# A recommendation tower on eight cores: the first block in two halves, the second block's products on GpSimd

## The chip, the cores and the metric

The kernel runs as one program on the 8 NeuronCores of one Trainium2 chip. Each core takes 64 of the 512 samples, and the cores do not exchange anything. The metric is the device time of one execution in microseconds (us), as the slowest core gives it. The engines are called PE (matrix products, TensorE), DVE (VectorE), ACT (ScalarE), POOL (GpSimd) and SP (which here only issues transfers). A quoted time counts from the start of the core's span unless it is a duration.

## The reference

For each of 512 samples, 64 embedding rows of 16 numbers are fetched from 64 tables (`e`, 512 x 64 x 16). Three layers then follow, each with 128 output maps; `x` starts as `e`:

```python
for W, b in ((W0, b0), (W1, b1), (W2, b2)):
    z = einsum('bhd,bfd->bhfd', x, e)             # every pair (map h, field f), per sample and embedding column
    x = einsum('oc,bcd->bod', W, z.reshape(B, h * f, d)) + b
    outs.append(x.sum(axis=2))
h = concatenate(outs + [dense_ctx], axis=1)       # 3 * 128 + 16 numbers for each sample
y = relu(relu(h @ W_top1 + b_top1) @ W_top2 + b_top2) @ W_top3
```

All is float32.

## The kernel before, in words

**Blocks and chunks.** A core's 64 samples form 4 blocks of 16. A block has 256 columns (sample times embedding column) and two chunks of 128 columns. So there are 8 chunks.

**Fetching a block.** POOL issues 8 indirect transfers (`gather`, L273), each bringing 128 embedding rows. For block 0, PE multiplies the rows by 0/1 matrices (`select_x0`, L742: 24 matmuls into six PSUM banks), which places every field on the partitions where layer 1 wants it (`x0h`, `x0f`); ACT copies the banks out (L597). Blocks 1 to 3 go by way of DRAM: SP stores the rows (`store_x0`, L370) and loads them back spread out (`spread_x0`, L374 and L380).

**Layer 1.** The symmetric pairs of fields make 18 tiles in 5 groups (four of four full-row tiles, one of two "pair" tiles). A group's products `x0h * x0f` are made by DVE in blocks 0 and 1 (L464, pair group L468) and by POOL in blocks 2 and 3 (L306), the pair group always by DVE. PE contracts a group into `l1_ps` (L641) with the weights `w0`, which DVE first folds (16 additions, L444) from two loads. A ring of three buffers holds the products. ACT and DVE then split the result into a high and a low part (`store_x1`, `low_x1`).

**Layer 2.** It is 16 "quads" for each chunk, 128 in all. Quad `n` multiplies `x1` with the weights of 4 fields into one of 5 PSUM banks `z_ps`; bank `n % 5` must be drained before quad `n + 5`. Quads 0 to 15 use the raw fp32 weights (L656), which come in four loads (`load_raw`, L362). All later quads use a high and a low half of the weights in three matmuls (L667, L668, L671). The halves are made in 8 slices: the high ones on ACT (L554), the low ones on DVE (slices 0 and 1, L522) and POOL (the rest, L280). A quad is drained in one of two ways: DVE multiplies and sums (`sum_quad`, 4 instructions, L494), or ACT scales (`scale_quad`, 4 instructions, L582) and DVE adds the bank to a running sum two quads later (`add_quad`, L505 or L508). When a chunk is summed, four small additions close it (`make_x2`, on POOL: L320, L313, L315, L324); PE then multiplies the result with the masked rows (`make_gram`, L694), in the chunk after at its quads 9 and 12.

**What sets the order.** Each engine's program is a list in the order in which the code was written, and semaphores are the only ties between the engines. Most engines run a loop over the quad number `n`, and tables say at which `n` a piece of other work stands: `L1_AT` (PE contracts a group), `PRODUCT_AHEAD` and `POOL_PRODUCTS_AT` (who makes products when), `SLICE_AT` (POOL's low slices), `FINISH_AT` (`make_x2`), `GRAM_AT`, `X1_AFTER`, `TURN_X0_AT`. An engine that waits holds everything behind it in its list. SP works its transfers off in program order; each raw-weight load waits there until the one before has landed. PE waits in `quad(n)` for the drain of quad `n - 5`:

```python
if n >= Z_BANKS:
    if by_act(n - Z_BANKS):
        pe.wait_ge(scaled_added, act_quads(n - Z_BANKS + 1))
    else:
        pe.wait_ge(dve_summed, dve_terms(n - Z_BANKS + 1))
```

After quad 127 comes the tail: last sums, last gram, layer 3 (L703) and the three dense layers.

## Time and profile before

| what | value |
|---|---|
| median of 3 runs | 197.19 us (197.01 to 198.92) |
| the profiled execution | 197.57 us |
| span of its slowest core (core 5) | 195.8 us; the cores lie between 189.6 and 195.8 us |
| PE busy | 176.2 us, 90% of the span |
| DVE / ACT / POOL busy | 136.6 / 108.2 / 90.3 us (70% / 55% / 46%) |
| chain that ended last, by engine | PE 49%, DVE 16%, DMA 11%, POOL 9%, ACT 7%, issue 6% |

The profile is of one execution on its slowest core. The busy shares are means over the whole span; the chain of waits follows back from the last instruction to whatever released each step, and so tells which engine or transfer set the time in which stretch. "PEclk" is the granted clock of PE as a share of its full speed: at 1.00 the level is 2.4 GHz, at 0.50 it is 1.2 GHz.

### The profile page before, as it was taken

How to read it: one execution, taken by the hardware profiler on the slowest of the kernel's cores; microseconds unless marked ns; L12 is line 12 of the kernel's file. 1: busy time of each engine (PE TensorE's matmuls, PEld its weight loads, DVE VectorE, ACT ScalarE, POOL GpSimd, SP SyncE). 2: the span in 40 equal slices, each digit the busy share in tenths (PEclk: the TensorE clock that was granted, in tenths of full speed). 3: DMA queues.
4: the chain of work that ended last, by engine and by line, in shares of the span. 5: the costliest groups of instructions: out<-in, count | busy, mean ns of one | idle time of the engine just before them, and what ended most of it. 6: DMA issues, size and time to landing. Idle time of an engine off the chain costs nothing.

```text
span 195.8 us, 3246 instructions; the slowest of 8 cores (189.6 to 195.8 us)
## 1 busy us (share of the span) xinstructions
PE 176.2 (90%) x1028; PEld 135.4 (69%) x1028; DVE 136.6 (70%) x353; ACT 108.2 (55%) x355; POOL 90.3 (46%) x100
## 2 busy tenths in 40 slices
PE   0997998995999993999998999999998999997984
PEld 0997985433687762777886777788665667676974
DVE  0115689978889889065889897879979989468000
ACT  2300675574245695066576967756697796481011
POOL 2862879875569979990089068006004003002000
PEclk9999999998899999589999999999999999998597
DMA  5992656395085079829106200000000000000000
GB/s 53 282 298 98 224 194 172 100 218 117 27 186 137 2 250 277 352 55 241 51 2 204 71 3 0 2 0 0 3 2 0 0 0 5 0 3 0 3 0 2
DMA packets 6449, 17.78 MB, mean 91 GB/s; under 512 B 1166, under 2 KB 3215, under 8 KB 5152
## 3 DMA queue, kind: packets, MB, share of 16 engines
q1 hardware_dynamic: 5408, 17.32, 30.7%
q0 software_dynamic: 1024, 0.26, 1.6%
q8 instruction: 8, 0.13, 0.3%
q14 instruction: 9, 0.07, 0.1%
HBM read 17.18 MB, written 0.39 MB: 90 GB/s over the span
## 4 chain that ended last, share of the span: by engine, by line
PE 49%; DVE 16%; DMA 11%; POOL 9%; ACT 7%; issue 6%; SPq 1%; DVEq 0%; ACTq 0%; POOLq 0%
PE l_ps L641 10%; PE z_ps L667 9%; PE z_ps L671 7%; PE z_ps L668 7%; DVE sums_dve L494 7%; DVE sums_act L508 5%; DMA emb<-in_table,table_rows 4%; POOL emb L273 4%; DMA x0f<-x0f_dram 4%; PE z_ps L703 3%; ACT z_ps L582 3%; PE g_ps L694 3%; PE z_ps L742 2%; PE l_ps L703 2%; DMA x0f_dram<-emb 2%
## 5 line engine op out<-in xcount | busy, mean ns | idle before, releaser
L582 ACT ACTIVATE z_ps<-z_ps,x0t 128x128 f32<-128x128 f32 x304 | 82.3, 365 | 48.1 <-PE z_ps L671 40.3
L494 DVE SCALAR_TENSOR_TENSOR sums_dve<-z_ps,x0t,sums_dve 128x128 f32<-128x128 f32 x192 | 53.8, 342 | 14.8 <-PE z_ps L671 13.8
L667 PE MATMUL z_ps<-w_high,x_high 128*128 128x512 f32 x112 | 50.2, 448 | 3.2 <-DVE sums_act L508 3.2
L508 DVE TENSOR_TENSOR sums_act<-z_ps,sums_act 128x512 f32<-128x512 f32 x68 | 46.6, 685 | 8.1 <-ACT z_ps L582 6.7
L668 PE MATMUL z_ps<-w_low,x_high 128*128 128x512 f32 x112 | 44.4, 397 | 0.0
L671 PE MATMUL z_ps<-w_high,x_low 128*128 128x512 f32 x112 | 44.3, 396 | 0.0
L641 PE MATMUL l_ps<-prod,w 128*128 128x256 f32 x144 | 37.1, 407 | 4.7 <-POOL prod L306 2.8
L273 POOL DMA_INDIRECT emb<-in_table,table_rows x32 | 32.0, 999 | 15.4 <-issue 6.4
L641 PEld LDWEIGHTS l_ps<-prod,w 128*128 128x128 f32 x144 | 29.0, 203 | 11.1 <-issue 6.4
L667 PEld LDWEIGHTS z_ps<-w_high,x_high 128*128 128x128 f32 x112 | 21.4, 191 | 14.0 <-DVE sums_act L508 8.3
L671 PEld LDWEIGHTS z_ps<-w_high,x_low 128*128 128x128 f32 x112 | 21.3, 190 | 5.1 <-DVE x_low L476 0.2
L668 PEld LDWEIGHTS z_ps<-w_low,x_high 128*128 128x128 f32 x112 | 21.4, 191 | 3.2
L306 POOL TENSOR_TENSOR prod<-x0h,x0f 128x512 f32<-128x512 f32 (+1 forms) x20 | 20.9, 1079 | 0.0
L280 POOL TENSOR_TENSOR w_low<-w,w_high 128x1024 fp32r<-128x1024 f32 x6 | 16.2, 2711 | 6.4 <-DVE prod L464 5.9
L320 POOL TENSOR_TENSOR sums_dve<-sums_dve 128x128 f32<-128x128 f32 x7 | 3.1, 450 | 29.2 <-DVE sums_dve L494 29.2
L747 PE MATMUL g_ps<-consts 128*128 128x128 f32 x84 | 11.8, 312 | 4.9 <-DMA consts<-in_consts 4.9
L656 PE MATMUL z_ps<-w,x 128*128 128x512 f32 x32 | 14.6, 605 | 0.8 <-ACT x L571 0.6
L464 DVE TENSOR_TENSOR prod<-x0h,x0f 128x512 f32<-128x512 f32 (+1 forms) x20 | 10.9, 596 | 6.0 <-ACT x0f L597 3.4
L747 PEld LDWEIGHTS g_ps<-consts 128*128 128x128 f32 x84 | 11.6, 227 | 4.9 <-DMA consts<-in_consts 4.9
L331 POOL TENSOR_SCALAR x0d<-x0t,consts 128x128 f32<-128x128 f32 x8 | 5.2, 660 | 21.0 <-ACT x0t L562 21.0
L313 POOL TENSOR_TENSOR sums_act<-sums_act 128x256 f32<-128x256 f32 x8 | 6.0, 750 | 15.1 <-DVE sums_act L508 14.7
L656 PEld LDWEIGHTS z_ps<-w,x 128*128 128x128 f32 x32 | 6.2, 199 | 8.5 <-issue 4.1
(65 smaller groups left out, 132.7 us busy)
## 6 DMA issues: line engine op xcount, KB each, us to landing
w<-in_w SPq DMA_DIRECT2D x8, 1024.0 KB, 8.8
...
prod<-in_w_second SPq DMA_DIRECT2D x1, 1024.0 KB, 11.5
...
emb<-in_table,table_rows POOLq DMA_INDIRECT x32, 7.0
...
```

The lines of the kernel that those rows point to most:

```text
L273: nc.gpsimd.indirect_dma_start(out=emb[:, q, :], out_offset=None, in_=ins["table"], in_offset=bass.IndirectOffsetOnAxis(ap=table_rows[:, q ...
L280: nc.gpsimd.tensor_tensor(weight_slice(w1_low, n), weight_slice(w1_raw, n), weight_slice(w1_high, n).bitcast(F32), ALU.subtract).then_inc( ...
L306: made = nc.gpsimd.tensor_tensor(prod_tiles(g, slice(0, P), s, count), left_tiles(g.c, i, count), right_tiles(g.c, j, step, count), ALU.mult)
L494: nc.vector.scalar_tensor_tensor(total, quad_bank(n)[:, f * MAPS:(f + 1) * MAPS], scale_of(n, f), total if term >= first + 2 else bias1[:, ...
L508: nc.vector.tensor_tensor(total, quad_bank(n), total, ALU.add).then_inc(scaled_added, 1)
L582: made = nc.scalar.mul(term, term, scale_of(n, f))
L641: mm = nc.tensor.matmul(l1_ps[:, 0:COLS], w0[:, L1_TILES.index(t), :], prod[:, g.buf, s * COLS:(s + 1) * COLS], start=g.first and s == 0, ...
L656: nc.tensor.matmul(quad_bank(n), x1[:, chunk], quad_weights(w1_raw, n), start=True, stop=True).then_inc(quad_done, 1)
L667: nc.tensor.matmul(quad_bank(n), high, quad_weights(w1_high, n), start=True, stop=False)
L668: nc.tensor.matmul(quad_bank(n), high, quad_weights(w1_low, n), start=False, stop=False)
L671: nc.tensor.matmul(quad_bank(n), low, quad_weights(w1_high, n), start=False, stop=True).then_inc(quad_done, 1)
L747: nc.tensor.matmul(t_ps, ident, ident, start=True, stop=True)
```

## The change

Block 0 is worked in two halves of 8 samples. Its 8 gathers bring one half each by fours, the selection takes a half's rows by two row groups of 64 partitions (matmuls of 64 rows by 64 columns, each pair of them on the upper and the lower rows), and layer 1 of block 0 becomes two "units" of 128 columns: the first stands ahead of quad 0, the second is spread over quads 0 to 9. The turned copies, `store_x1` and `low_x1` go by units too. Block 1's four full-row product groups move from DVE to POOL, and the closing additions of chunk 0 from POOL to DVE. The gathers of blocks 0, 1 and 2 stand in a row on POOL, with the low slices 3 and 4 behind them; slices 0 to 2 are DVE's, inside its loop; 5 to 7 are POOL's, without their former waits for DVE's products. The raw-weight loads all begin once both loads of `w0` have landed. The second load of `w0` has another place (in `x0f`'s buffer for block 1). Line numbers of the changed code are higher by 20 to 60; where a row below shows them, the words say what they are.

On POOL, from the end of the first gathers to the products of block 2's first group, the list was this (L280 low slices, L331 masks, L320 to L324 the closing additions of chunk 0):

```order
L273 DMA emb<-in_table,table_rows 128x16 x8
L331 TENSOR_SCALAR x0d<-x0t,consts 128x2x64 [waits x0t_ready]
L331 TENSOR_SCALAR x0d<-x0t,consts 128x2x64
L280 TENSOR_TENSOR w_low<-w,w_high 128x1024 [waits w_high_ready,prod_ready] x3
L331 TENSOR_SCALAR x0d<-x0t,consts 128x2x64 [waits x0t_ready]
L331 TENSOR_SCALAR x0d<-x0t,consts 128x2x64
L320 TENSOR_TENSOR sums_dve<-sums_dve 128x128 [waits dve_summed]
L313 TENSOR_TENSOR sums_act<-sums_act 128x256 [waits scaled_added]
L315 TENSOR_TENSOR sums_act<-sums_act 128x128 [waits act_folded]
L324 TENSOR_TENSOR x2t<-sums_dve,sums_act 128x128 [waits act_folded,chunk_summed]
```

In the changed kernel the same stretch is this (L303 low slices, L352 masks, L327 products; the first product row of block 2 is the last row):

```order
L327 TENSOR_TENSOR prod<-x0h,x0f 128x512 [waits prod_used,x0f_in1_1]
L327 TENSOR_TENSOR prod<-x0h,x0f 128x512
L327 TENSOR_TENSOR prod<-x0h,x0f 128x512 [waits prod_used]
L327 TENSOR_TENSOR prod<-x0h,x0f 128x512
L327 TENSOR_TENSOR prod<-x0h,x0f 128x512 [waits prod_used,x0h_in1_1]
L327 TENSOR_TENSOR prod<-x0h,x0f 128x256 x2
L352 TENSOR_SCALAR x0d<-x0t,consts 128x2x64 [waits x0t_ready]
L352 TENSOR_SCALAR x0d<-x0t,consts 128x2x64
L303 TENSOR_TENSOR w_low<-w,w_high 128x1024 [waits w_high_ready] x3
L327 TENSOR_TENSOR prod<-x0h,x0f 128x256 [waits prod_used,x0f_in2_0,x0h_in2_0]
```

Seven product instructions (and three of the first group, ahead of these) have come in before the three slices, the closing additions have gone, and the slices have lost their wait for `prod_ready`.

On DVE, around quad 20, the changed list is this (L518 `sum_quad`, L529 and L532 `add_quad`, L490 the pair products of block 1, L537 and L539 the two foldings and L544 and L547 the two additions that close chunk 0):

```order
L532 TENSOR_TENSOR sums_act<-z_ps,sums_act 128x512 [waits scaled_added,scaled_ready]
L518 SCALAR_TENSOR_TENSOR sums_dve<-z_ps,x0t,sums_dve 128x128 [waits dve_summed,quad_done]
L518 SCALAR_TENSOR_TENSOR sums_dve<-z_ps,x0t,sums_dve 128x128 [waits dve_summed] x3
L490 TENSOR_TENSOR prod<-x0h,x0f 64x256 [waits x0f_in1_1,x0f_in1_0,x0h_in1_1,x0h_in1_0,prod_used]
L490 TENSOR_TENSOR prod<-x0h,x0f 64x256 x3
L537 TENSOR_TENSOR sums_act<-sums_act 128x256 [waits scaled_added]
L539 TENSOR_TENSOR sums_act<-sums_act 128x128 [waits act_folded]
L544 TENSOR_TENSOR sums_dve<-sums_dve 128x128 [waits dve_summed]
L547 TENSOR_TENSOR x2t<-sums_dve,sums_act 128x128 [waits chunk_summed,act_folded]
L532 TENSOR_TENSOR sums_act<-z_ps,sums_act 128x512 [waits scaled_added,scaled_ready] x3
```

Before, the pair products stood alone between two `add_quad`; now eight instructions whose operands all lie in SBUF stand in a row there, with the additions of quads 19, 21 and 22 behind them.

The diff, cut to its core:

```diff
-ACT_QUADS_AT = {0: [6, 7, 9, 10, 12, 13, 15], NCHUNKS - 1: [1, 2, 4, 5, 7, 8, 10, 11, 13]}
+ACT_QUADS_AT = {0: [4, 6, 7, 9, 10, 12, 13, 15], 1: [1, 2, 3, 5, 6, 7, 9, 10, 11, 13, 14], NCHUNKS - 1: [1, 2, 4, 5, 7, 8, 10, 11, 13]}
-L1_AT = [[14, 16, 19, 22, 26], [5, 10, 16, 22, 27], [3, 9, 15, 21, 27]]
-PRODUCT_AHEAD, POOL_PRODUCTS_AT = [5, 7, 7], [None, None, [0, 2, 7, 12], [0, 2, 7, 12]]
+L1_AT = {1: [4, 6, 7, 8, 9], 2: [18, 20, 22, 24, 26], 3: [37, 42, 48, 54, 59], 4: [67, 73, 79, 85, 91]}
+PRODUCTS_AT = {1: [1, 3, 4, 5, 6], 2: [12, 13, 14, 15, 20], 3: [23, 32, 39, 44, 52], 4: [62, 66, 71, 76, 84]}
+SELECT_AT, TURN_SECOND_AT = 1, 3
+FINISH_AT, GRAM_AT, DVE_X2 = 4, (9, 12), (0,)
-RAW_PIECES, SPLIT_SLICES, DVE_SLICES = 4, 8, 2
-SLICE_AT = {12: (4, 7), 15: (5, 8), 18: (6, 9), 22: (7, 10)}
+RAW_PIECES, SPLIT_SLICES, DVE_SLICES = 4, 8, 3
+EARLY_HIGH, HIGH_AT = 2, {1: 2, 2: 3, 4: 4, 5: 5, 8: 6, 11: 7}
+DVE_SLICE_AT = {12: 0, 13: 1, 15: 2}
+EARLY_LOW, SLICE_AT = (3, 4), {20: 5, 21: 6, 22: 7}
-        self.by_pool = c >= 2 and all(i != PAIR for i, _ in self.tiles)
+        self.by_pool = self.c >= 1 and all(i != PAIR for i, _ in self.tiles)
-WARM_UP = 42
+WARM_UP, FOLD_AHEAD = 22, 2
...
-            for q in range(LOOKUPS):
-                gather(0, q)
-            pool.wait_ge(gathered[0], 16 * LOOKUPS)
-            for q in range(LOOKUPS, 2 * LOOKUPS):
-                gather(1, q)
-            pool.wait_ge(prod_ready, NGROUPS)
-            for n in range(DVE_SLICES, SPLIT_SLICES // 2):
-                weights_low(n)
-            for q in range(2 * LOOKUPS, 3 * LOOKUPS):
-                gather(2, q)
+            for u in range(CHUNKS):
+                for q in range(u * HALF_LOOKUPS, (u + 1) * HALF_LOOKUPS):
+                    gather(gathered_half[u], q)
+            pool.wait_ge(gathered_half[1], 16 * HALF_LOOKUPS)
+            for c in (1, 2):
+                for q in range(c * LOOKUPS, (c + 1) * LOOKUPS):
+                    gather(gathered[c], q)
+            for n in EARLY_LOW:
+                weights_low(n)
...
-            ahead = {QUADS + 5 + q: (3, 3 * LOOKUPS + q) for q in range(LOOKUPS)}
+            ahead = {BLOCK_QUADS + 5 + q: 3 * LOOKUPS + q for q in range(LOOKUPS)}
                 if n in SLICE_AT:
-                    pool.wait_ge(prod_ready, SLICE_AT[n][1])
-                    weights_low(SLICE_AT[n][0])
+                    weights_low(SLICE_AT[n])
...
+                if c == 1:
+                    sp.wait_ge(w0_folded, N_SECOND)
-            load_raw(0)
-            sp.wait_ge(gathered[0], 16 * LOOKUPS)
-            for n in range(1, RAW_PIECES):
-                if n > 1:
+            sp.wait_ge(w0_in, 16 * 2)
+            for n in range(RAW_PIECES):
+                if n:
                     sp.wait_ge(raw_in[n - 1], 16)
                 load_raw(n)
...
+                if n in DVE_SLICE_AT:
+                    weights_low(DVE_SLICE_AT[n])
+                if n >= QUADS and n % QUADS == FINISH_AT and chunk_of(n) - 1 in DVE_X2:
+                    fold_act(chunk_of(n) - 1)
+                    finish_x2(chunk_of(n) - 1)
...
+            def select_x0(u, pair):
+                rows = emb[:, half_lookups(u), :].rearrange("p q d -> p (q d)")
+                for t, (kind, tile) in enumerate(X0_BANKS[pair]):
+                    for s in range(2):
+                        part = slice(s * HALF, (s + 1) * HALF)
+                        tiles, at = (sel_h, s * NI0 + tile) if kind == "h" else (sel_f, s * NJ + tile)
+                        mm = nc.tensor.matmul(x0_ps[u][pair][:, s, t * HALF:(t + 1) * HALF], tiles[part, at * P:(at + 1) * P], rows[part],
+                                              start=True, stop=True)
+                mm.then_inc(x0_spread, 1)
+            pe.wait_ge(gathered_half[0], 16 * HALF_LOOKUPS)
+            select_x0(0, 0)
+            select_x0(0, 1)
+            turn_half(0)
             for g in GROUPS[:NGROUPS]:
                 contract(g)
+            pe.wait_ge(gathered_half[1], 16 * HALF_LOOKUPS)
+            pe.wait_ge(x0t_ready, 1)
+            select_x0(1, 0)
             for n in range(NQUADS):
+                if n == SELECT_AT:
+                    pe.wait_ge(x0_copied, N_COPIES + len(X0_COPIES[0]))
+                    select_x0(1, 1)
+                if n == TURN_SECOND_AT:
+                    pe.wait_ge(x0_copied, 2 * N_COPIES)
+                    turn_half(1)
                 if n in GROUP_AT:
                     contract(GROUP_AT[n])
```

## Rows read from the trace of the kernel before

**Rows 1.** The cores' spans and mean granted TensorE clock.

```profile
core 5: 195.8 us, clock 0.951
```

**Rows 2.** The chain of waits, in order of time: start us, us, what.

```profile
12.72 5.09 DMA emb<-in_table,table_rows
17.95 4.70 PE z_ps L742 x40
...
37.67 7.03 DMA x0f<-x0f_dram
```

**Rows 3.** PE's timeline: start, us, line, operation, operands, count, [idle before <-releaser].

```profile
23.49 7.93 PE L641 MATMUL l_ps<-prod,w 128*128 128x256 f32 x36
31.99 8.42 PE L656 MATMUL z_ps<-w,x 128*128 128x512 f32 x19 [0.56 <-ACT x L571]
```

**Rows 4.** DVE's timeline from 12 to 29 us, same columns.

```profile
13.68 4.04 DVE L444 TENSOR_TENSOR w<-w,prod 64x128 f32<-64x128 f32 x16 [8.03 <-DMA prod<-in_w_second]
...
21.53 3.44 DVE L464 TENSOR_TENSOR prod<-x0h,x0f 128x512 f32<-128x512 f32 x6 [0.39 <-ACT x0f L597]
...
27.15 1.73 DVE L468 TENSOR_TENSOR prod<-x0h,x0f 64x256 f32<-64x256 f32 x4 [0.36 <-PE l_ps L641]
```

**Rows 5.** SP's own timeline, the raw-weight loads 1 to 3.

```profile
17.83 13.09 SPq L362 DMA_DIRECT2D w<-in_w  x3
```

**Rows 6.** The raw-weight loads as a source line: issue to landing.

```profile
DMA to landing us min/median/max: 5.4/6.4/14.6
```

**Rows 7.** DMA issues: operands, queue, KB each, median us to landing.

```profile
prod<-in_w_second SPq DMA_DIRECT2D x1, 1024.0 KB, 11.5
```

**Rows 8.** PE's timeline from 44 to 76 us.

```profile
46.71 3.48 PE L641 MATMUL l_ps<-prod,w 128*128 128x256 f32 x8 [1.97 <-DVE prod L464]
...
51.91 1.89 PE L641 MATMUL l_ps<-prod,w 128*128 128x256 f32 x8
...
58.24 0.39 PE L667 MATMUL z_ps<-w_high,x_high 128*128 128x512 f32 x1
...
70.58 0.42 PE L667 MATMUL z_ps<-w_high,x_high 128*128 128x512 f32 x1
```

**Rows 9.** PE's timeline around 78 us, and the last quad.

```profile
78.54 3.75 PE L641 MATMUL l_ps<-prod,w 128*128 128x256 f32 x8 [2.77 <-POOL prod L306]
...
84.61 0.40 PE L667 MATMUL z_ps<-w_high,x_high 128*128 128x512 f32 x1
...
175.78 0.39 PE L667 MATMUL z_ps<-w_high,x_high 128*128 128x512 f32 x1
```

**Rows 10.** POOL's timeline: low slices, masks, product groups.

```profile
28.96 3.38 POOL L280 TENSOR_TENSOR w_low<-w,w_high 128x1024 fp32r<-128x1024 f32 x1 [0.48 <-DVE prod L468]
...
57.60 2.40 POOL L280 TENSOR_TENSOR w_low<-w,w_high 128x1024 fp32r<-128x1024 f32 x1 [1.55 <-DVE prod L464]
59.99 1.18 POOL L331 TENSOR_SCALAR x0d<-x0t,consts 128x128 f32<-128x128 f32 x2
...
75.77 5.07 POOL L306 TENSOR_TENSOR prod<-x0h,x0f 128x256 f32<-128x256 f32 x5
```

**Rows 11.** DVE's timeline, two low slices and one pair product.

```profile
28.91 4.51 DVE L522 TENSOR_TENSOR w_low<-w,w_high 128x1024 fp32r<-128x1024 f32 x2
...
60.19 2.56 DVE L468 TENSOR_TENSOR prod<-x0h,x0f 64x256 f32<-64x256 f32 x4
```

**Rows 12.** The two low slices of DVE as a source line.

```profile
L522 DVE TENSOR_TENSOR w_low<-w,w_high x2: 1225/2298/3371, 28.9 to 30.0; 128x1024 fp32r<-128x1024 f32 x2
```

**Rows 13.** Stretches: from:to, length, busy (instructions) of PE, PEld, DVE, ACT, POOL, PEclk, DMA.

```profile
47.00:50.40 3.40, 3.40 (x9) 2.69 (x8) 3.29 (x9) 0.00 (x0) 0.92 (x1) 0.50 0.08 19
...
80.00:84.50 4.50, 4.50 (x12) 3.58 (x11) 0.00 (x0) 0.83 (x4) 4.28 (x7) 0.50 0.64 247
```

**Rows 14.** PE's timeline, small matmuls of the tail.

```profile
179.90 0.42 PE L694 MATMUL g_ps<-x0d,x2t 32*128 32x130 f32 x2 [1.41 <-DVE x2t L516]
179.91 0.44 PE L694 MATMUL z_ps<-x0d,x2t 32*128 32x130 f32 x2
```

More of the change, by code:

```diff
@@ L23 @@
 NBLOCKS = BATCH // SAMPLES
+NUNITS = NBLOCKS + 1
 COLS = SAMPLES * EMBED
@@ L28 @@
 CHUNK_SAMPLES = P // EMBED
+HALF_LOOKUPS = CHUNK_SAMPLES // 2
 PAIR_COLS = 2 * (FIELDS + 1)
@@ L89, in groups_by, with unit_of @@
+def unit_of(n):
+    k = n // QUADS
+    return k if k < CHUNKS else k // CHUNKS + 1
+GROUPS = [Group(u, x) for u in range(NUNITS) for x in range(NGROUPS)]
+GROUP_AT = {L1_AT[g.u][g.x]: g for g in GROUPS if g.u}
+PRODUCT_AT = {PRODUCTS_AT[g.u][g.x]: g for g in GROUPS if g.u and not g.by_pool}
+POOL_PRODUCT_AT = {PRODUCTS_AT[g.u][g.x]: g for g in GROUPS if g.by_pool}
 def groups_by(pool, end):
     return sum(g.by_pool == pool for g in GROUPS[:end])
-X1_AT = {(c - 1) * BLOCK_QUADS + L1_AT[c - 1][-1] + X1_AFTER: c for c in range(1, NBLOCKS)}
+X1_AT = {L1_AT[u][-1] + X1_AFTER[u]: u for u in range(1, NUNITS)}
@@ L259, in dlrm_tower, with prod_tiles, left_tiles, right_tiles @@
         x0f_tiles = x0f[:, :, :].rearrange("p e (n k) -> p e n k", k=COLS)
-        def prod_tiles(g, rows, first, count):
-            return prod[rows, g.buf, first * COLS:(first + count) * COLS].rearrange("p (n k) -> p n k", k=COLS)
-        def left_tiles(c, i, count):
-            return x0h_tiles[:, c % 2, i, :].unsqueeze(1).to_broadcast([P, count, COLS])
-        def right_tiles(c, j, step, count):
-            return x0f_tiles[:, c % 2, j:j + (count - 1) * step + 1:step, :]
+        def prod_tiles(g, first, count):
+            return prod[:, g.buf, first * COLS:(first + count) * COLS].rearrange("p (n k) -> p n k", k=COLS)[:, :, g.cols]
+        def left_tiles(g, i, count):
+            rows = x0h_tiles[:, g.c % 2, i, g.cols]
+            return rows.unsqueeze(1).to_broadcast([P, count, g.cols.stop - g.cols.start])
+        def right_tiles(g, j, step, count):
+            return x0f_tiles[:, g.c % 2, j:j + (count - 1) * step + 1:step, g.cols]
         @block.gpsimd
         def _(pool):
-            def gather(c, q):
+            def gather(done, q):
                 nc.gpsimd.indirect_dma_start(
@@ L633, in contract @@
             def contract(g):
-                if g.first and g.c:
-                    pe.wait_ge(x1_low_ready, g.c)
+                if g.first and g.u:
+                    pe.wait_ge(x1_low_ready, g.u)
+                if g.u == 0:
+                    pe.wait_ge(w0_folded, sum(i != PAIR for i, _ in L1_TILES[:4 * (g.x + 1)]))
                 if g.by_pool:
```

200 lines of the change are left out of this document (109 added, 91 removed).

## The prediction

> **What bounds the kernel now.** I read the spans first: core 5 is the slowest, 195.8 us [rows 1]. The profiled execution took 197.57 us, 1.77 outside the span; the median, 197.19, is 0.38 below it. So I work on core 5 and scale by one rule: from quad 39 (84.61) to the last quad (175.78) are 91.2 us, and from there to the end of the span 20.0 [rows 9, 1]. The change hardly touches what lies behind quad 39, so
>
> time = 197.2 + (new start of quad 39 - 84.6).
>
> Next the chain of waits up to there. It is no steady PE: the last gather of block 0 (12.72 plus 5.09), the selection (4.70 and some), layer 1 of block 0, the first quad at 31.99, a wait for block 1's rows that come back from DRAM by 44.70 (37.67 plus 7.03), and a wait for POOL's first product group of block 2 [rows 2, 3, 9]. The reader is to see in PE's timeline its two holes: 1.97 us ahead of 46.71, 2.77 ahead of 78.54 [rows 8, 9]. Behind each the granted clock is 0.50, that is the 1.2 GHz level: in 47.0 to 50.4, and still in 80.0 to 84.5 [rows 13].
>
> A third view matters: DVE and POOL side by side. DVE's two low slices are alike; the first took 1225 ns and the second 3371 [rows 12]. DVE started at 28.91 and POOL its own low slice at 28.96. That slice took 3.38 [rows 10, 11], against 2.40 for the one at 57.60, when DVE had none [rows 10]. It waited for DVE's first (to 30.1), ran its 2.2 to 32.34; DVE's second, due at 30.1, ended 1.1 later, at 33.4. So an instruction of DVE with both operands in SBUF and one of POOL do not run together: each waits for the other's whole instruction, in turns.
>
> **The start.** Half a block needs four gathers. Their pitch is about 1.2, so the fourth is issued near 7.9 and, with the 5.09 of the last one, lands at 12.95 instead of 17.81 [rows 2]. The selection's 24 matmuls become 24 of 64 columns per half, 12 in each of two steps. Full-row records took 0.117 (4.70 over 40) [rows 2]; matmuls on different row groups overlapped at 179.90 and 179.91, four of them in 0.43 [rows 14], 0.055 for a record. A step of 24 records takes 1.3 by the latter, 2.8 by the former; I take 1.3, since these too alternate between row groups.
>
> DVE then binds: `w0_second` lands at 13.65 (2.12 plus 11.5) [rows 7]; 12 of 16 foldings ahead of the first product are 3.0 of 4.04 [rows 4]; the other four 1.0. Unit 0's products have half the columns: six instructions of 512 took 3.44 and four of 256 took 1.73 [rows 4], so six of 256 are about 2.0 and eight of 128 some 1.6, a little over half each: 3.6. Unit 0's products end at 21.3, PE contracts the last group by 21.8, selects for the second half (1.3), and starts quad 0 at 23.3 instead of 31.99 [rows 3]: **8.7 earlier**.
>
> **What comes early and finds its input late.** The raw weights now start only when `w0` is in, 13.65, and each waits for the one before; at 5.4 to 6.4 each [rows 6] they land near 19.5, 25.8, 31.9 and 37.9. Before, 1 to 3 were issued in a row of 13.09 from 17.83 [rows 5]. Quads 0 to 17 then run from 23.3 to 46.3: 16 at 0.86 (19 records in 8.42, two for a quad [rows 3]) and 2 at 0.69 are 15.1, unit 1's contraction at half its 7.93 [rows 3] 3.9, the second selection 1.6, and 2.4 for waits on the third raw piece and the low slices. The stores of block 1 stand behind the raw loads on SP. With raw load 3 issued about 1.2 later than before, its rows land near 45.9 instead of 44.7 [rows 2]. Only then can POOL make block 1's first group (three instructions, 2.63 of the five that took 5.07 [rows 10]), and DVE's low slice 2 takes 1.1 of that in turns: the group is ready at 49.7. PE stands from 46.3 to 49.8, 3.5 instead of 1.97, and of the 8.7 some 5 are left (quad 18 at 51.5 against 55.0).
>
> **Where the change turns.** From 49.8 PE does a group, three quads and a group: 6.3, by the same piece from 51.91 to 58.24 [rows 8]. DVE sums quad 20 and (1.0 for its four instructions) reaches its eight SBUF-only instructions at 57.2 as well: four pair products, 1.73 alone [rows 4], and four closing additions of chunk 0, about 1.0. POOL is busy throughout: its groups 1 to 3 to 57.2 (four groups, at 5.07 for two, less the first's 2.63: 7.5), masks 1.18, three low slices at 2.40, then block 2's first group, 2.63 [rows 10]. Its slices had waits for DVE's products and have none now. Beside the masks the pair products took 2.56 [rows 11], not 1.73. The four additions then fall behind one POOL instruction each, in turns. **Lower bound:** masks and pairs overlap, and three additions wait for a slice each, one for a product (0.73): closing ends at 68.3. **Upper bound:** all of both lists one after the other: 57.2 + 1.18 + 7.2 + 2.63 + 2.7 = 70.9. Of the two I take the middle, 69.6, since nothing in the rows tells which of the pair products meet a slice. Behind them on DVE stands the addition of quad 19 (0.69), and quad 24 needs its bank. Without this PE would be at quad 24 at 61.3 (quad 20 ends at 56.1; two groups 3.1, three quads 2.1); it now starts at 70.3: **a new stall of 9.0 us**. ACT, which drains other banks, and the gram of chunk 0 wait with it.
>
> Quads 24 to 31 are 5.5, the last group 0.9, two grams 0.8, and I add 2.5 for the lower clock, which after a hole of 2.77 cost some 3 us [rows 13]. Quad 32 starts at 80.0 instead of 70.58 [rows 8]. From there to quad 39 it was 14.0, with 2.77 of a hole and some 3 of low clock that fall away, since POOL makes block 2's first groups during the stall: 8.2. Quad 39 is at 88.2, and the time 197.2 + 3.6: **I forecast 200.8.** By the bounds (68.3 or 70.9, the clock 0 to 5) this case runs from 197.0 to 204.6; both ends together are unlikely, and I give it 198 to 203.
>
> Costed at nothing: fewer warm-up matmuls (PE waits for the rows behind them anyway; if it starts at 1.2 GHz for it, the first steps grow by 1 to 2 us ahead of DVE's foldings, which hide it); ACT's high slices inside its loop (POOL needs the last only at 58; raw quads do not use them); gathers of block 3 at quads 37 to 44, whose first use I put at 114.5 against PE's 116; without that 1.5 us of cover it is a stall of the same size.
>
> The trace's turn-taking has its rule: the Trainium skill, "SBUF — State Buffer", section "Who interferes with whom", says that a DVE instruction with two SBUF inputs contends with a GpSimd instruction that reads SBUF, that the pair of ports is locked for the whole instruction, and that the order of issue decides who blocks. By that rule the stall stands, and our 1225 and 3371 ns agree with it; without it the forecast would be the first rival's.
>
> **Rivals.**
> (a) *DVE is not held*: it gets its eight instructions through in 2.7 (to 59.9), because POOL is late or idle there, as when its groups wait for the ring of three product buffers. Its place is DVE at quad 20, its price the 9.0 us and the 2.5 of clock. It decides at 61: if the addition of quad 19 is done by then, PE never stops. Quad 32 is at 68.5, quad 39 at 76.7, the time **189.3** (188 to 191). For it: DVE's pair at 60.19 lost only 0.8 beside masks and short additions [rows 11]. Against: 7.2 us of slices without a gate in the list. Chance 0.22.
> (b) *Half the stall*: DVE gets two instructions in for each of POOL's, or comes before the slices have begun. Quad 24 near 66, with the low clock cost halved: 191 to 197.5. For it: instructions that are ready back to back might slip in. Against: the one meeting of long instructions shown alternates [rows 10 to 12]. Chance 0.15.
> (c) *The start does less than it says*: selection steps at 2.8 and rows landing at 15. Quad 0 is 3 later, but quads 4 to 15 wait for raw weights anyway; 1 to 3 reach block 1's groups, and with the stall the time is 202 to 206. Chance 0.08.
>
> On (c): the Trainium skill, "TensorEngine Tiling (Array Packing)", section "Key Properties", says that changing the tiling mode drains TensorE. It would add little here, with some eight changes of mode: the full gram of four matmuls took 0.43 with its change included, which agrees; the sums stand without it.
>
> The forecast has 0.55.
>
> **Range and chances.** From 189 to 204: half of (a), nearly all of (b) and of the forecast, half of (c): 0.11 + 0.15 + 0.52 + 0.04 = 0.82. The likeliest case alone: 198 to 203. One per cent, about what a measurement here tells from no change, is 195.2 to 199.2. Faster: (a) 0.22 and half of (b): 0.29. Same: half of (b) and the lower end of the forecast, 0.17. Slower: 0.54.
>
> **What would show it.** Right: first quad near 23.3; the group ahead of quad 18 at 49.8 with a hole of 3 to 4 before it and POOL's product as releaser; DVE's four closing additions 1 to 3 us apart between POOL's slices; PE idle from 61 to about 70, released by the addition to `sums_act`; no hole near 78; clock 0.50 after the long hole. Wrong: if the additions take 0.3 each, the lock is not at work there and the time is near 189; if the first quad is later than 26, the start is mis-sized; if the last 91.2 us grow, the products of blocks 2 and 3 or the late gathers have become late.

## The result and the profile after

The changed kernel took 227.62 us (median of 4 runs, 226.74 to 228.67) against 197.1 for the kernel before in the same comparison: a ratio of 1.155, 95% interval 1.144 to 1.165. The forecast was 200.8, the range 189 to 204. "Slower" was right, though some 17 of the 30.5 us, the distance between the dies below, come from a step that the prediction did not have; the time lies 23.6 us above the range.

The spans say at once that the two dies take different times. The profiled execution (226.74):

```profile
core 1: 224.9 us, clock 0.893
...
core 4: 200.4 us, clock 0.951
core 5: 203.4 us, clock 0.944
...
die 0 (median of its cores): 218.9 us, clock 0.903
die 1 (median of its cores): 202.1 us, clock 0.947
```

The cores of die 1 end 1 to 4.5 us behind where the prediction put the kernel (its span would have been 199.4). Those of die 0 are some 17 us later, and core 1 sets the time. In all six executions of this comparison the cores of die 0 lay between 213 and 227; those of die 1 lay between 200 and 208 in three of them and reached 221 in the others. Before, the medians of the two dies were 194.0 and 190.9. Most kernels below have, like this one, one die that is longer at a lower clock, so a time without an interval is the median of all executions.

Starts of some quads by PE's timeline, predicted and on three cores:

| | predicted | core 4 | core 5 | core 1 |
|---|---|---|---|---|
| quad 0 | 23.3 | 23.6 | 24.0 | **46.5** |
| quad 18 | 51.5 | 50.5 | 54.9 | 77.9 |
| quad 24 | 70.3 | 72.5 | 73.9 | 95.8 |
| quad 39 | 88.2 | 91.0 | 91.7 | 114.3 |
| quad 127 | 179.4 | 181.5 | 183.3 | 205.6 |
| end of span | 199.4 | 200.4 | 203.4 | 224.9 |

On core 1, 23.2 us of the 25.5 too many at the end are there at quad 0, 3.2 come by quad 18; nothing after that matters.

**The start on die 0.** PE's timeline of core 0, same columns as [rows 3]:

```profile
23.79 1.55 PE L794 MATMUL g_ps<-emb,gram 64*128 64x64 f32 x24
25.27 1.12 PE L713 MATMUL z_ps<-w,x 128*128 128x512 f32 x2
42.33 2.83 PE L794 MATMUL g_ps<-emb,gram 64*128 64x64 f32 x24 [15.93 <-ACT x0f L597]
```

ACT's timeline of the same core:

```profile
24.57 0.31 ACT L626 ACTIVATE x_high<-x 128x128 fp32r<-128x128 f32 x1
41.40 0.38 ACT L597 ACTIVATE x0h<-g_ps 128x256 f32<-128x256 f32 x1 [16.52 <-remote]
```

DVE's, whose first sum waits for quad 0:

```profile
41.55 0.61 DVE L518 SCALAR_TENSOR_TENSOR sums_dve<-z_ps,x0t,bias 128x128 f32<-128x128 f32 x2 [16.28 <-remote]
```

And POOL's, the first and the last of the 16 gathers of blocks 1 and 2:

```profile
18.50 0.94 POOL L296 DMA_INDIRECT emb<-in_table,table_rows  x1 [5.18 <-DMA emb<-in_table,table_rows]
...
37.26 0.94 POOL L296 DMA_INDIRECT emb<-in_table,table_rows  x1 [0.30 <-issue]
```

PE selects for the second half at 23.79 and starts quad 0 at 25.27, two us after the forecast. The profile has the selection's matmuls over at 25.3 (it records their starts and models their ends), but ACT, which only waits for them, copies their result at 41.40, and PE's next selection waits for that copy. On core 4 the same wait of ACT is 0.79. The releaser that the profile gives ACT and DVE, "remote", is no engine of this core, and the cores exchange nothing. The trace has the signal of that selection at 41.38 and the one of quad 0, over by 26.4, at 41.42. What ended 3.2 before is POOL's row of gathers, at 38.2. On core 1 the same happens one step sooner; its chain of waits (start, us, what):

```profile
6.50 15.58 another core or an unknown queue
22.98 15.50 another core or an unknown queue
```

There ACT stands until 22.11 and again until 38.50; the last gather ended at 34.2. ACT's first copy is at 14.9 to 15.4 on the other cores, so some 7 us of the first wait are too many; it ends in the middle of the row, and PE is slow there too (the 48 matmuls of the first half's selection start between 13.0 and 19.4, on core 4 between 13.4 and 16.1). The second wait is the hold. So on each of these four cores one signal of PE reaches ACT only 2.9 to 4.5 us after the row of gathers has ended. No core of die 1 shows it in this execution, with the same row.

**Quad 24.** PE's timeline of core 5:

```profile
24.00 1.13 PE L713 MATMUL z_ps<-w,x 128*128 128x512 f32 x2
...
40.30 1.80 PE L698 MATMUL l_ps<-prod,w 128*128 128x128 f32 x8 [4.04 <-DVE prod L486]
...
62.61 1.89 PE L698 MATMUL l_ps<-prod,w 128*128 128x256 f32 x8
73.89 0.80 PE L724 MATMUL z_ps<-w_high,x_high 128*128 128x512 f32 x1 [9.38 <-DVE sums_act L532]
```

DVE's timeline of core 5 (L486 unit 1's products, L490 pair products, L537 to L547 the closing of chunk 0, L532 `add_quad`):

```profile
34.06 6.19 DVE L486 TENSOR_TENSOR prod<-x0h,x0f 128x256 f32<-128x256 f32 x3
...
60.16 8.39 DVE L490 TENSOR_TENSOR prod<-x0h,x0f 64x256 f32<-64x256 f32 x4
68.59 1.38 DVE L537 TENSOR_TENSOR sums_act<-sums_act 128x256 f32<-128x256 f32 x1
70.00 0.69 DVE L539 TENSOR_TENSOR sums_act<-sums_act 128x128 f32<-128x128 f32 x1
70.61 1.34 DVE L544 TENSOR_TENSOR sums_dve<-sums_dve 128x128 f32<-128x128 f32 x1
72.06 1.17 DVE L547 TENSOR_TENSOR x2t<-sums_dve,sums_act 128x128 f32<-128x128 f32 x1
73.15 2.27 DVE L532 TENSOR_TENSOR sums_act<-z_ps,sums_act 128x512 f32<-128x512 f32 x3
```

POOL's timeline of core 5 (L303 low slices, L327 products):

```profile
34.56 4.66 POOL L303 TENSOR_TENSOR w_low<-w,w_high 128x1024 fp32r<-128x1024 f32 x2
...
60.08 7.33 POOL L303 TENSOR_TENSOR w_low<-w,w_high 128x1024 fp32r<-128x1024 f32 x3
67.37 5.71 POOL L327 TENSOR_TENSOR prod<-x0h,x0f 128x256 f32<-128x256 f32 x5
```

This is the stall that was forecast. The four pair products, 1.73 alone [rows 4], take 8.39 beside POOL's three slices, the four closing steps 4.6 beside its products, and PE stands for 9.38 (forecast: 9.0), released by `add_quad`. The same meeting is there once more, unforecast: DVE's last three products of unit 1 take 6.19 beside slices 3 and 4, and PE stands 4.04.

### The profile page after: what moved, and what is told of

It is laid out like the page before. It is cut to its first block, busy times and chain, and to the rows that moved or that the text cites. A ratio compares the mean times of both kernels' runs of the same rounds, so it can differ in the third digit from the quotient of the medians.

```text
span 224.9 us, 3384 instructions; the slowest of 8 cores (200.4 to 224.9 us)
## 1 busy us (share of the span) xinstructions
PE 178.8 (79%) x1079; PEld 135.6 (60%) x1079; DVE 146.1 (65%) x357; ACT 111.9 (50%) x370; POOL 93.4 (42%) x105
## 4 chain that ended last, share of the span: by engine, by line
PE 42%; DVE 21%; another core or an unknown queue 14%; issue 8%; DMA 6%; ACT 5%; POOL 2%; SPq 1%; DVEq 0%; ACTq 0%; POOLq 0%
PE l_ps L698 10%; PE z_ps L724 8%; DVE sums_dve L518 6%; PE z_ps L728 6%; PE z_ps L725 6%; DVE prod L490 5%; DVE sums_act L532 4%; DVE prod L486 3%; PE z_ps L713 3%; PE z_ps L759 2%; ACT z_ps L633 2%; PE g_ps L750 2%; PE l_ps L759 2%; DMA emb<-in_table,table_rows 2%
## 5 line engine op out<-in xcount | busy, mean ns | idle before, releaser
L633 ACT ACTIVATE z_ps<-z_ps,x0t 128x128 f32<-128x128 f32 x312 | 85.1, 363 | 56.2 <-PE z_ps L728 45.7
L724 PE MATMUL z_ps<-w_high,x_high 128*128 128x512 f32 x112 | 50.5, 451 | 12.3 <-DVE sums_act L532 12.2
L518 DVE SCALAR_TENSOR_TENSOR sums_dve<-z_ps,x0t,sums_dve 128x128 f32<-128x128 f32 x184 | 51.9, 342 | 12.3 <-PE z_ps L728 9.1
L698 PE MATMUL l_ps<-prod,w 128*128 128x256 f32 (+1 forms) x180 | 39.0, 366 | 21.7 <-DVE prod L486 18.0
L532 DVE TENSOR_TENSOR sums_act<-z_ps,sums_act 128x512 f32<-128x512 f32 x70 | 47.9, 685 | 11.9 <-ACT z_ps L633 9.6
L698 PEld LDWEIGHTS l_ps<-prod,w 128*128 128x128 f32 x180 | 32.4, 213 | 29.5 <-issue 24.2
L327 POOL TENSOR_TENSOR prod<-x0h,x0f 128x512 f32<-128x512 f32 (+1 forms) x30 | 31.6, 1084 | 22.1 <-PE l_ps L698 13.3
L296 POOL DMA_INDIRECT emb<-in_table,table_rows x32 | 30.9, 967 | 14.0 <-issue 7.2
L486 DVE TENSOR_TENSOR prod<-x0h,x0f 128x256 f32<-128x256 f32 (+1 forms) x20 | 10.2, 572 | 21.6 <-ACT x0f L597 14.1
L303 POOL TENSOR_TENSOR w_low<-w,w_high 128x1024 fp32r<-128x1024 f32 x5 | 12.1, 2435 | 16.9 <-ACT w_high L590 16.9
L713 PE MATMUL z_ps<-w,x 128*128 128x512 f32 x32 | 17.1, 659 | 0.0
L490 DVE TENSOR_TENSOR prod<-x0h,x0f 64x256 f32<-64x256 f32 (+1 forms) x20 | 15.7, 786 | 1.1 <-PE l_ps L698 0.8
L334 POOL TENSOR_TENSOR sums_act<-sums_act 128x256 f32<-128x256 f32 x7 | 5.1, 729 | 15.2 <-DVE sums_act L532 14.9
L807 PE MATMUL g_ps<-consts 128*128 128x128 f32 x44 | 7.4, 350 | 4.6 <-DMA consts<-in_consts 4.6
L807 PEld LDWEIGHTS g_ps<-consts 128*128 128x128 f32 x44 | 7.2, 263 | 4.6 <-DMA consts<-in_consts 4.6
L597 ACT ACTIVATE x0f<-z_ps 128x512 f32<-128x512 f32 x2 | 1.2, 594 | 15.5 <-remote 15.5
```

The source lines that it names most:

```text
L296: nc.gpsimd.indirect_dma_start(out=emb[:, q, :], out_offset=None, in_=ins["table"], in_offset=bass.IndirectOffsetOnAxis(ap=table_rows[:, q ...
L327: made = nc.gpsimd.tensor_tensor(prod_tiles(g, s, count), left_tiles(g, i, count), right_tiles(g, j, step, count), ALU.mult)
L486: made = nc.vector.tensor_tensor(prod_tiles(g, s, count), left_tiles(g, i, count), right_tiles(g, j, step, count), ALU.mult)
L490: made = nc.vector.tensor_tensor(prod_tiles(g, s, 1)[rows, 0, :], x0h_tiles[HALF:P, g.c % 2, e, g.cols], x0f_tiles[HALF:P, g.c % 2, 2 * e ...
L518: nc.vector.scalar_tensor_tensor(total, quad_bank(n)[:, f * MAPS:(f + 1) * MAPS], scale_of(n, f), total if term >= first + 2 else bias1[:, ...
L532: nc.vector.tensor_tensor(total, quad_bank(n), total, ALU.add).then_inc(scaled_added, 1)
```

## The experiments

Two theories for the start. **A**: the selection by row groups (two halves of 64 partitions in flight) holds PE's signals up. **B**: the long row of gathers on POOL does. For the 9 us at quad 24, POOL's slices are the suspect. The kernel before took 197.8 to 198.0 in each of the four sets of runs; the changed kernel is compared at its 227.62. The held die was die 0 in the e and g runs; the f and h runs were on another chip, and there it was die 1.

### Full rows in the selection (e1)

```diff
-tiles[part, at * P:(at + 1) * P], rows[part],
+tiles[:, at * P:(at + 1) * P], rows,
```

The selection then takes all 128 rows in each matmul. The 0/1 matrices are zero on the other half's 64 rows, so the numbers stay the same.

> The changed kernel, with the selection matmuls over all 128 rows again (64 columns each, still in halves of 8 samples); nothing else. On cores 0 to 3 of the changed kernel PE's completions of the selection came some 16 us late (ACT's copy of the second half at 41.4 us on core 0, PE's selection shown at 23.8 to 25.3). Theory A, the matmuls on row groups of 64 are what PE gets stuck on: the hole of 16 to 20 us at quad 0 or 1 on cores 0 to 3 goes, all cores lie near 200 to 206 us, and the time is 204 to 209. Theory B, the traffic at that time (24 gathers in a row beside the raw-weight loads) holds PE up whatever the selection looks like: the hole stays, 222 to 229. A full-row record costs 0.06 us more, so under either theory the steps of 24 records grow by 1 to 1.5 us.

Measured: 230.59 us. Quad 1 is at 46.7 to 54.1 on die 0, as held as before (45.1 to 49.0). **A falls.**

### Block 2's gathers behind the low slices (e2)

```diff
-            for c in (1, 2):
-                for q in range(c * LOOKUPS, (c + 1) * LOOKUPS):
-                    gather(gathered[c], q)
+            for q in range(LOOKUPS, 2 * LOOKUPS):
+                gather(gathered[1], q)
             for n in EARLY_LOW:
                 weights_low(n)
+            for q in range(2 * LOOKUPS, 3 * LOOKUPS):
+                gather(gathered[2], q)
```

> The changed kernel, with the 8 gathers of block 2 behind the low slices 3 and 4 on POOL, as before the change; 16 gathers instead of 24 in a row. Theory A (row groups): the hole on cores 0 to 3 stays as it is, time 224 to 229. Theory B (gathers in a row): the last gather of the row is issued near 28 instead of 38, the hole ends some 8 to 10 us earlier, time 215 to 220.

Measured: 219.04 us, 8.6 less. PE's timeline of core 0:

```profile
26.86 1.12 PE L714 MATMUL z_ps<-w,x 128*128 128x512 f32 x2 [1.40 <-ACT x L623]
30.37 2.83 PE L795 MATMUL g_ps<-emb,gram 64*128 64x64 f32 x24 [2.38 <-ACT x0f L598]
```

The last gather of POOL's first row there:

```profile
26.76 0.94 POOL L296 DMA_INDIRECT emb<-in_table,table_rows  x1 [0.30 <-issue]
```

The hole of 15.93 is 2.38, with the row ending at 27.7 instead of 38.2. **B holds**: the hold ends about when the row does. Core 0 is 12 earlier at quad 1, but only 5.5 at quad 18 (67.0 against 72.5): block 2's gathers now stand between the slices and block 1's products, and POOL begins these at 52.03 against 57.05.

### POOL's slices 5 to 7 behind the closing of chunk 0 (e3)

```diff
                 if n in SLICE_AT:
+                    pool.wait_ge(x2_ready, 1)
                     weights_low(SLICE_AT[n])
```

> The changed kernel, with POOL's low slices 5 to 7 held until DVE has closed chunk 0, so that DVE's eight SBUF-only instructions meet no long POOL instruction. By the prediction's step (port lock between DVE and POOL): the hole ahead of quad 24, 9 to 12 us on every core, shrinks to 1 to 4 us (slice 5 is then late for quad 26: 2.4 us alone), and quad 32 to 127 move earlier by 6 to 9 us; the time falls from 227.6 to 219 to 222. Rival, that hole is the wait of quad 24 on something else (ACT's scaling, the gram): within 2 us of 227.6. The hole on cores 0 to 3 at quad 1 stays under both.

Measured: 216.21 us, 11.4 less, where 6 to 9 were expected. DVE's timeline of core 5:

```profile
62.24 1.73 DVE L491 TENSOR_TENSOR prod<-x0h,x0f 64x256 f32<-64x256 f32 x4
63.99 0.43 DVE L538 TENSOR_TENSOR sums_act<-sums_act 128x256 f32<-128x256 f32 x1
64.45 0.29 DVE L540 TENSOR_TENSOR sums_act<-sums_act 128x128 f32<-128x128 f32 x1
64.66 0.28 DVE L545 TENSOR_TENSOR sums_dve<-sums_dve 128x128 f32<-128x128 f32 x1
65.05 0.29 DVE L548 TENSOR_TENSOR x2t<-sums_dve,sums_act 128x128 f32<-128x128 f32 x1
```

Eight instructions in 3.1 us instead of 13.1; PE goes into quad 24 at 66.20 without a hole. The term of the prediction's sum (9.0 and 2.5 for the clock) is confirmed, alone and at its size. Die 1, which has no hold, is at 191.4 to 194.0, where it was before the change (189.6 to 195.8): even with neither hold nor this stall the kernel is no faster.

### Raw weights loaded as before (e4)

```diff
-            sp.wait_ge(w0_in, 16 * 2)
-            for n in range(RAW_PIECES):
-                if n:
+            load_raw(0)
+            sp.wait_ge(gathered_half[1], 16 * HALF_LOOKUPS)
+            for n in range(1, RAW_PIECES):
+                if n > 1:
                     sp.wait_ge(raw_in[n - 1], 16)
                 load_raw(n)
```

> The changed kernel, with the raw-weight loads where they were before: piece 0 at the start, pieces 1 to 3 after block 0's gathers. Theory A (row groups): the hole at quad 1 on cores 0 to 3 stays within 2 us, time 224 to 229. Theory B in the form that the raw loads hold PE up: the hole moves or shrinks by more than 4 us. Cores 4 to 7: the fold weights land up to 3 us later because piece 0 shares the transfers with them, so quad 0 starts up to 3 us later.

Measured: 228.59 us. Quad 1 is at 43.9 to 51.6 on die 0: moving the loads neither removes nor shortens the hold.

### Both edits, e2 and e3 (f1)

> The changed kernel, with block 2's gathers behind the low slices 3 and 4, and with POOL's low slices 5 to 7 held until DVE has closed chunk 0. If the two holes are independent (theory B for the gathers, the port between DVE and POOL for quad 24), the gains of the two runs add: 227.6 - 8.6 - 11.4 = 207.6, range 204 to 211. If they are the same time counted twice, the result stays near the better of the two, 214 to 217.

Measured: 209.43 us. The two gains nearly add up: 8.6 + 11.4 = 20.0, and 18.2 were measured. 11.6 above the kernel before are left; the die that is not held is at 193.1 to 196.2.

### Fewer warm-up matmuls (f2)

```diff
-WARM_UP, FOLD_AHEAD = 22, 2
+WARM_UP, FOLD_AHEAD = 2, 2
```

> The changed kernel with 2 warm-up matmuls instead of 22, so PE issues 40 records fewer before the selection. Theory B (PE is held as long as the row of gathers runs): on cores 0 to 3 the hold ends as before, 3 to 5 us behind the last gather's issue, near 40 to 42 us, and the time stays 224 to 230. Rival: PE is held after a certain number of its own instructions (the number it has issued fills something up); then the hold starts later by the time of 40 records or more, and is shorter by several us or gone on some cores, time under 222.

Measured: 224.39 us, the same hold (quad 0 at 40 to 45 on die 1). That PE has issued 40 records fewer does not change it.

### The 16 gathers behind quad 3 (f3)

```diff
             pool.wait_ge(gathered_half[1], 16 * HALF_LOOKUPS)
+            pool.wait_ge(quad_done, 4)
             for c in (1, 2):
```

> The changed kernel with POOL's row of 16 gathers (blocks 1 and 2) held until quad 3 is done. Theory B: no hole at quads 0 and 1 on any core, quad 0 at 23 to 26 and quad 3 by 31 everywhere; the gathers run from 30 to 49, block 1's rows come 6 to 8 us later, and on cores 0 to 3 PE is held somewhere in 32 to 53 instead, for about as long. Theory C (the gathers hold PE only while the raw-weight loads run beside them): the hold is short, since the raw loads end near 37; cores 0 to 3 gain 6 to 10 us on the changed kernel. Theory A' (PE stops by itself, whatever POOL does): the hole at quad 0 or 1 stays.

Measured: 220.07 us, one execution. Quad 0 is at 23.7 to 27.1 on all eight cores. The hold moves with the row: PE of core 7, whose gathers run from 32.3 to 51.9:

```profile
57.01 5.18 PE L714 MATMUL z_ps<-w,x 128*128 128x512 f32 x8 [14.35 <-DVE sums_act L533]
```

DVE of core 7, which had waited for PE, and POOL's last gather:

```profile
55.23 1.13 DVE L519 SCALAR_TENSOR_TENSOR sums_dve<-z_ps,x0t,sums_dve 128x128 f32<-128x128 f32 x4 [16.17 <-remote]
```

```profile
50.96 0.95 POOL L296 DMA_INDIRECT emb<-in_table,table_rows  x1 [0.27 <-issue]
```

PE stands at quad 12, although the selection is long over and PE is at plain products of raw weights. On core 0, not held, the price is another one, block 1's late rows and POOL's late products:

```profile
63.30 3.52 PE L699 MATMUL l_ps<-prod,w 128*128 128x256 f32 x8 [14.96 <-POOL prod L328]
```

### The row alone in the kernel before (g2)

```diff
+            for q in range(2 * LOOKUPS, 3 * LOOKUPS):
+                gather(2, q)
             pool.wait_ge(prod_ready, NGROUPS)
             for n in range(DVE_SLICES, SPLIT_SLICES // 2):
                 weights_low(n)
-            for q in range(2 * LOOKUPS, 3 * LOOKUPS):
-                gather(2, q)
```

> The kernel before, with one thing alone: block 2's eight gathers directly behind block 1's on POOL, a row of 16, and the two low slices behind them. Theory B (a long row of gathers holds PE on one die's cores): PE, which on those cores is held 2 to 4.6 us in the selection and layer 1 before, is held until 2 to 5 us after the last gather of the row (issue near 38), quad 0 starts at 38 to 43 there and stays at 31 to 32 on the other die; the time is 203 to 208. Rival (it takes the changed kernel's early start or its halves to be held): time within 2 us of 197.8, or a little more for the two low slices that come 9 us later, and no core's quad 0 later than 37.

Measured: 207.49 us, 9.7 slower than before, by this one move. PE of core 3, and its first quad:

```profile
42.64 4.58 PE L641 MATMUL l_ps<-prod,w 128*128 128x256 f32 x12 [13.87 <-DVE prod L464]
47.78 10.57 PE L656 MATMUL z_ps<-w,x 128*128 128x512 f32 x24 [0.56 <-ACT x L571]
```

POOL's last gather there:

```profile
36.32 0.94 POOL L273 DMA_INDIRECT emb<-in_table,table_rows  x1 [0.27 <-issue]
```

Quad 0 is at 41.4 to 47.8 on die 0, at 31.1 to 33.5 on die 1, as in [rows 3]; die 1, which has the two low slices late too, ends at 191.0 to 194.5, no later than before. The hold needs nothing of the halves, only the row. And the kernel before has a small one that core 5 does not show. PE of core 3, before:

```profile
31.26 2.89 PE L641 MATMUL l_ps<-prod,w 128*128 128x256 f32 x12 [1.89 <-DVE prod L464]
34.71 11.90 PE L656 MATMUL z_ps<-w,x 128*128 128x512 f32 x24 [0.56 <-ACT x L571]
```

That is 2.7 later than core 5, core 1 even 3.9 (35.89), beside a row of eight gathers that ended at 27.6 on core 1.

### Getting the gain back (f4, g1, g3, h1, h2)

f4 is e2 with block 1's products back on DVE (at quads 16, 17, 19, 21 and 23) and the closing of chunk 0 back on POOL:

```diff
-by_pool = self.c >= 1 and ...
+by_pool = self.c >= 2 and ...
-2: [12, 13, 14, 15, 20]
+2: [16, 17, 19, 21, 23]
-FINISH_AT, GRAM_AT, DVE_X2 = 4, (9, 12), (0,)
+FINISH_AT, GRAM_AT, DVE_X2 = 4, (9, 12), ()
```

> The changed kernel with block 1's four product groups back on DVE (at quads 16, 17, 19 and 21, the pair group at 23), chunk 0's closing additions back on POOL, and block 2's gathers behind the low slices 3 and 4. Theory (both holes are POOL's doing: the gathers in a row, and long POOL instructions against DVE's SBUF-only ones): the hole at quad 24 becomes the sum of shorter ones, as before the change; with the earlier start the cores 4 to 7 come to 188 to 195 and the cores 0 to 3, still held to about 27, to 193 to 201: time 196 to 203. Rival: DVE is now too full from quad 8 to 26 (its summing plus the products beside POOL's slices), and the time is over 206.

Measured: 216.71 us, a miss; the time is the rival's. From quad 17 to quad 18 it takes 8.8 us on every core: on core 3 DVE comes to the first group at 52.57, behind its slice 2 and the sums of a quad. PE of core 3:

```profile
54.07 3.75 PE L699 MATMUL l_ps<-prod,w 128*128 128x256 f32 x8 [4.19 <-DVE prod L487]
```

g1 has e3's gate, and block 2's gathers in two rows of four (`four(c, half)` issues four of a block's gathers), the first behind a part of unit 1's products, slice 3 and the second behind all of them:

```diff
+            pool.wait_ge(prod_ready, NGROUPS + 2)
+            four(2, 0)
+            pool.wait_ge(prod_ready, 2 * NGROUPS)
+            weights_low(EARLY_LOW[0])
+            four(2, 1)
+            weights_low(EARLY_LOW[1])
```

> The changed kernel with POOL's low slices 5 to 7 held until chunk 0 is closed, low slice 3 held until DVE's products of unit 1 are done, and block 2's eight gathers in two rows of four, the first behind DVE's second group of unit 1, the others between low slices 3 and 4. Theory (PE is held by long rows of gathers on the cores of one die; DVE's SBUF-only instructions are held by POOL's long ones): against the run with slices 5 to 7 held and block 2's gathers behind slices 3 and 4 (209.4), the hole of 6 to 7 us that all cores have between quads 2 and 4 goes (DVE's products of unit 1 met slices 3 and 4 there), and the free die's cores come to 187 to 191, the held die's to 194 to 198: time 195 to 201. Rival: the hole only moves, since slice 3 or 4 then meets DVE's slices 0 to 2, time 204 to 210.

Measured: 209.09 us, a miss. Quads 4 to 8 run through (6.1 to 6.3 us on all cores), but quad 18 is 10.7 to 11.1 behind quad 17: on core 4 POOL, with gathers, a slice and masks ahead, comes to block 1's products at 53.19, and PE was through quad 17 at 49.5.

g3 cuts block 1's gathers in rows of four too (the second behind quad 0), with the slices and block 2's gathers behind unit 1's products; e3's gate stays:

```diff
+            four(1, 0)
+            pool.wait_ge(quad_done, 1)
+            four(1, 1)
+            pool.wait_ge(prod_ready, 2 * NGROUPS)
+            weights_low(EARLY_LOW[0])
+            four(2, 0)
+            weights_low(EARLY_LOW[1])
+            four(2, 1)
```

> As the run with split rows, but the gathers of blocks 1 and 2 in four rows of four: the second row behind quad 0, block 2's two rows behind low slices 3 and 4. Theory B: rows of four hold PE not at all or under 2 us on any core, so quad 0 is at 23 to 27 on all eight cores; block 1's rows land 3 to 5 us later, which costs less than that, since they stand behind the raw-weight loads. All cores 187 to 194, time 190 to 196, and under the kernel before. Rival: rows of four hold PE as well (it is the gather itself, not its row), quad 0 up to 33 on one die, time 197 to 203.

Measured: 204.59 us, ratio to the kernel before 1.038 (1.023 to 1.052), a miss in the time. Quad 0 is at 23.8 to 28.8 on all cores: rows of four cost little. PE of core 2:

```profile
58.27 3.50 PE L706 MATMUL l_ps<-prod,w 128*128 128x256 f32 x8 [10.29 <-POOL prod L334]
```

POOL of core 2:

```profile
53.36 0.94 POOL L296 DMA_INDIRECT emb<-in_table,table_rows  x1 [0.30 <-issue]
...
55.51 10.15 POOL L334 TENSOR_TENSOR prod<-x0h,x0f 128x256 f32<-128x256 f32 x10
```

PE is through quad 17 at 48.0, and POOL, with gathers and slices ahead of it, comes to block 1's products at 55.51.

h1 is g3 with the first four gathers of block 2 behind quad 3, ahead of the first slice; h2 moves slice 4 behind block 1's second product group as well (by `SLICE_AT`). h1 against g3:

```diff
+            pool.wait_ge(quad_done, 4)
+            four(2, 0)
             pool.wait_ge(prod_ready, 2 * NGROUPS)
             weights_low(EARLY_LOW[0])
-            four(2, 0)
-            weights_low(EARLY_LOW[1])
             four(2, 1)
+            weights_low(EARLY_LOW[1])
```

"The run before it" in the expectation for h1 is h2, which stands below it here.

> The same as the run before it, but low slice 4 stands ahead of block 1's products, behind the fourth row of gathers. Theory: POOL comes to the products 2.4 us (alone) to 3.9 us (beside DVE's slices) later, quad 18 as much later if block 1's rows are in by then: 2 to 4 us above the other kernel. If block 1's rows come later than that, no difference.

Measured: 203.26 us, ratio 1.016 (1.010 to 1.023), the lowest median of the variants. It is 2.1 below h2's and not 2 to 4 above, a miss, though the executions of either spread over more than 6 us. Quad 18 follows quad 17 after 5 to 11 us.

> The changed kernel with the gathers of blocks 1 and 2 in four rows of four (the second behind quad 0, the third behind quad 3, the fourth behind low slice 3, which itself waits for DVE's products of unit 1), low slice 4 behind block 1's second product group, slices 5 to 7 held until chunk 0 is closed. Theory (the whole gap of the changed kernel to the one before is POOL's order: rows of gathers that hold PE, and long instructions that meet DVE's): quad 0 at 24 to 29 on all cores; POOL's last gather ends near 44 instead of 54, so block 1's first group is ready at 49 to 51 and quad 18 starts at 50 to 54 instead of 61; the time is 204.6 less 7 to 10, 193 to 198, level with or under the kernel before. Rival 1: rows of four that follow each other with 1 to 2 us between hold PE like a row of sixteen, and one die's cores lose 4 us or more at quads 1 to 8: 198 to 204. Rival 2: what is lost at quad 18 comes from block 1's rows on SP and not from POOL's gathers: 202 to 206.

Measured: 205.37 us, ratio 1.036 (1.031 to 1.042), a miss. Quad 18 follows quad 17 after 4 to 9 us; core 7 reaches quad 0 at 30.9, and core 6 loses 9.4 between quads 16 and 17. On seven of the eight cores POOL goes into block 1's products without a pause (at 47.0 to 54.4), so there its list, and not block 1's rows (rival 2), still sets when they begin. None of the variants beats the kernel before.

## Why the prediction was wrong

**The step that failed: the gathers in a row have no term in the sum.** The start of 23.3, "8.7 earlier", was worked without them; they were taken for POOL's own time, and are not even listed under "costed at nothing". Their order is what most of the excess hangs on: on die 0 a signal of PE waits 15.5 to 17.3 us for ACT to see it, e2 gives back 8.6 by moving eight of them, g2 costs 9.7 by it in the kernel before. Where the hold falls, the start is not 8.7 earlier but 10 to 15 later (quad 2 at 46.9 to 50.0 on die 0, before at 33.1 to 37.7). Core 5, on which the whole prediction was worked, lies on the die that showed nothing. "The slowest core" was the wrong guide: the other cores' first quads, 33.2 to 35.9 on three cores of die 0 against 31.2 to 32.0 on die 1, were in the trace of before and would have asked the question.

**The start, without the hold, was right**: quad 0 at 23.6 to 24.0 on cores 4, 5 and 7 (23.3), at 25.6 on core 6. A selection step took 1.55 for 24 records (1.3 taken, 2.8 as upper bound), so rival (c) had no ground in its matmuls.

**Block 1's group ahead of quad 18**: core 4 began it at 48.71 (49.8), with POOL's product as releaser, as forecast; the hole before it was 1.52 and not 3.5. Quad 18 was at 50.5 (51.5). Cores 5 and 6, later by a hole before quad 8, had none there. The prediction's "some 5 are left" does not fit its own quad starts, 51.5 and 55.0, which leave 3.5; its sum goes by the starts.

**Quads 2 to 8, mis-sized.** "2.4 for waits" left out that DVE's products of unit 1 meet slices 3 and 4: 6.19 for three instructions, a hole of 4.04 on core 5. Quad 18 is 3.4 later there than forecast.

**Quad 24, right in place and size**: a hole of 9.38 for 9.0, with the low clock behind it (0.50, the 1.2 GHz level, from 74 to 77); e3 takes it away by the cause named. Rivals (a) and (b) fall. Which of DVE's instructions meet the slices the prediction had left open: it was the pair products (8.39, not the 2.56 of its lower bound), while the four additions took 4.6 beside block 2's products. In total the eight took 13.1, for 12.4 from 57.2 to 69.6. The turn-taking was too kind, though. DVE's slice 2 on core 4:

```profile
47.72 9.44 DVE L470 TENSOR_TENSOR w_low<-w,w_high 128x1024 fp32r<-128x1024 f32 x1
```

and POOL beside it:

```profile
45.92 10.15 POOL L327 TENSOR_TENSOR prod<-x0h,x0f 128x256 f32<-128x256 f32 x10
```

One instruction of 1.2 us waited through about eight of POOL's, where the prediction let each wait for one. The Trainium skill, "SBUF — State Buffer", section "Who interferes with whom", which the prediction drew on, has the shared ports as an exclusive lock, and a DVE instruction with two SBUF inputs contending with a GpSimd instruction that reads SBUF. The trace agrees: 9.44 beside POOL's row, 1.2 alone. The 9.44 also says that the one who waits does not always get the next turn. The same section says that PE and ACT "never wait on anyone". ACT waits 16.52 here for PE's selection; since nothing shows that a port is the cause, the number stands beside the rule rather than against it.

**Behind quad 39** nothing happened: 90.5 to 91.6 us to quad 127 (91.2), no hole near quad 37.

**Where the early start goes, hold aside.** Core 5 of e3, with neither hold nor the stall at quad 24 (DVE's products of unit 1 still meet slices 3 and 4), has quad 0 6.6 earlier than core 5 of before (25.4 and 32.0), quad 18 2.0 later (57.0 and 55.0), quad 37 1.1 earlier (80.6 and 81.7). Unit 1's selection and products moved behind quad 0, where PE needs them anyway, and POOL, which now makes block 1's products, has two slices and 16 gathers ahead of them. PE starts sooner and waits sooner. That these are the whole reason is argued, not shown: no variant with an earlier start takes less time than the kernel before.

**Open.** By what PE's signals are held, and why on one die only, no run shows; nor whether the matmuls themselves are late or only their signals, since the profile models a matmul's end. In all 15 profiles the die with the hold is the one whose records of signals and landings are incomplete (in the changed kernel 1496 to 1575 signals a core on die 0, 2016 to 2031 on die 1). Every time here is of an execution for which the profiler's spans and clocks are on record, so that the recording itself takes part in the hold is a rival that no run excludes. Whether the length of the row alone counts is not separated from what else is under way; rows of four cost mostly under 2 us, on single cores 5 to 7 (g3, h1, h2), rows of eight 2 to 7 (before, e2) and on single cores up to 10 (f4, g1), the one of 16 about 16.
